# First four up projections of the feed-forward stage interleaved with the last units of softmax attention

## What was changed

The last pair of attention (`slot(PAIRS - 1, ...)`) is taken out of the loops of ScalarE and VectorE, and the three draining slots are written out on every engine, with parts of the feed-forward stage's first pair between them. TensorE runs `up(0, 0)` after the transposes of unit 62, the two halves of `up(0, 1)` around the transposes of unit 63, `up(0, 2)` between the two output products, and `up(0, 3)` after them. The first three use the bank `pQK`, the fourth `pV` and `pG`. The common wait for `soft.out_added` ahead of the feed-forward part is gone; the weights of the first tiles are loaded, subtracted and split during the last units. The buffers `f_raw_1` and `f_base_1` move out of `acc`, and `raw2` and `base2` move into it. In `soft`, `rst_read` is the counter that ScalarE raises when it has read a unit's norms out of `pQK`.

```diff
@@ -68,7 +68,7 @@
     "ones_r": 140416,
 }
 AT_SWIGLU = {
-    "wf": 0, "wf_hi_0": 4096, "wf_lo_0": 8192, "raw2": 12288, "base2": 16384, "sgn2": 20480, "wf2": 24576,
+    "wf_hi_0": 0, "f_raw_1": 4096, "f_base_1": 8192, "wf_lo_0": 12288, "wf": 16384, "sgn2": 20480, "wf2": 24576,
     "wf_hi_1": 28672, "wf_lo_1": 32768, "of_hi": 36864, "of_lo": 45056, "silu": 49152, "hid": 51200,
     "gf_hi": 80128, "gf_lo": 88320,
 }
...
-            sp.wait_ge(between.res_ready, TT)
-            load_ffn(sp, m, fw_in, fm_in, 0, 0)
...
-    raw2 = sbuf("raw2", [P, 2, D])
-    base2 = sbuf("base2", [P, 2, D])
+    raw2 = m.acc[:, 4:6, :]
+    base2 = m.acc[:, 6:8, :]
...
@@ -1525,17 +1528,16 @@
     def sync(sp):
         def pair(t, first=False):
             for p in range(2):
+                ge(sp, wf_done, 4 * t + 2 * p - 2)
                 if first and p == 1:
-                    sp.wait_ge(soft.tr_done, 4 * UNITS)
-                if not (first and p == 0):
-                    ge(sp, wf_done, 4 * t + 2 * p - 2)
-                    load_ffn(sp, m, fw_in, fm_in, t, p)
+                    sp.wait_ge(soft.k_done, UNITS - 1)
+                load_ffn(sp, m, fw_in, fm_in, t, p)
             if first:
-                sp.wait_ge(soft.wv_lo_done, PAIRS)
+                sp.wait_ge(soft.tr_done, 4 * UNITS)
             ge(sp, wf2_done, t)
             for p in range(2):
-                sp.dma_start(raw2[:, p], fw_in[bass.ds(2 * t + p, 1), :, 2, :].rearrange("o p n -> (o p) n")).then_inc(o_loaded, 16)
-                sp.dma_start(base2[:, p], fm_in[bass.ds(2 * t + p, 1), :, 2, :].rearrange("o p n -> (o p) n")).then_inc(o_loaded, 16)
+                sp.dma_start(raw2[:, p, :], fw_in[bass.ds(2 * t + p, 1), :, 2, :].rearrange("o p n -> (o p) n")).then_inc(o_loaded, 16)
+                sp.dma_start(base2[:, p, :], fm_in[bass.ds(2 * t + p, 1), :, 2, :].rearrange("o p n -> (o p) n")).then_inc(o_loaded, 16)
 
         pair(0, first=True)
         with sp.Fori(1, FP) as t:
...
@@ -1548,14 +1550,17 @@
     def gpsimd(pool):
         def difference2(t):
             pool.wait_ge(o_loaded, 64 * t + 64)
-            nc.gpsimd.tensor_tensor(raw2[:], raw2[:], base2[:], ALU.subtract).then_inc(d2_done, 1)
+            nc.gpsimd.tensor_tensor(raw2, raw2, base2, ALU.subtract).then_inc(d2_done, 1)
 
         def low2(t):
             pool.wait_ge(o_hi_done, t + 1)
             nc.gpsimd.tensor_tensor(o_lo[:], wf2[:], o_hi[:].bitcast(f32), ALU.subtract).then_inc(o_lo_done, 1)
 
-        pool.wait_ge(soft.out_added, TT * PAIRS)
-        with pool.Fori(0, FP - 1) as t:
+        difference2(0)
+        subtract_base(nc, m, pool, 1, 0)
+        pool.wait_ge(soft.out_done, 8 * PAIRS)
+        low2(0)
+        with pool.Fori(1, FP - 1) as t:
             subtract_base(nc, m, pool, t, 1)
             difference2(t)
             subtract_base(nc, m, pool, t + 1, 0)
...
-        def slot(t, u, outs=True):
-            U = 4 * t + u
+        def up(t, u, pair_banks, freed, kinds=(0, 1)):
             p, b = u // 2, u % 2
             if b == 0:
                 pe.wait_ge(w_lo_done, 2 * t + p + 1)
-            ge(pe, hid_done, U - 1)
-            for k in range(2):
+            ge(pe, hid_done, freed)
+            for k in kinds:
                 for c in range(DC):
-                    ins = mm3(nc, bank[b][k], w_hi[p][:, k, c, :], w_lo[p][:, k, c, :], xT_hi[:, c, b * SEQ:(b + 1) * SEQ],
+                    ins = mm3(nc, pair_banks[k], w_hi[p][:, k, c, :], w_lo[p][:, k, c, :], xT_hi[:, c, b * SEQ:(b + 1) * SEQ],
                               xT_lo[:, c, b * SEQ:(b + 1) * SEQ], c == 0, c == DC - 1)
-            ins.then_inc(up_done, 1)
-            if outs and u < 2:
+            if 1 in kinds:
+                ins.then_inc(up_done, 1)
+
+        def slot(t, u):
+            up(t, u, bank[u % 2], 4 * t + u - 1)
+            if u < 2:
                 output(t, u)
-            if outs and u == 3:
+            if u == 3:
                 pe.wait_ge(out_added, 8 * t)
 
...
@@ -1733,8 +1764,11 @@
         m.acc = sbuf("acc", [P, TT, D])
         m.sq_acc = sbuf("sq_acc", [P, BATCH, SEQ])
 
-        m.f_raw = [m.acc[:, 0:2, :], m.acc[:, 4:6, :]]
-        m.f_base = [m.acc[:, 2:4, :], m.acc[:, 6:8, :]]
+        def shared_ffn(name, shape, dtype=f32):
+            return nc.alloc_sbuf_tensor_at(name, shape, dtype, offset=BASE + REGION + AT_SWIGLU[name], align_bytes=LINE)
+
+        m.f_raw = [m.acc[:, 0:2, :], shared_ffn("f_raw_1", [P, 2, D])[:]]
+        m.f_base = [m.acc[:, 2:4, :], shared_ffn("f_base_1", [P, 2, D])[:]]
         m.f_sgn = m.sq_acc[:]
         m.f_loaded = [sem("f_loaded_even"), sem("f_loaded_odd")]
         m.f_d_done = sem("f_d_done")
...
@@ -1806,6 +1841,9 @@
                 after.split_low(1, 1)
                 between.output_bias(pool, 1)
                 after.run()
+                subtract_base(nc, m, pool, 0, 0)
+                subtract_base(nc, m, pool, 0, 1)
+                after.split_output(PAIRS - 1)
                 swiglu[1](pool)
 
             @block.scalar
...
@@ -1849,7 +1887,42 @@
                 after.normed_high(1)
                 after.probs_high(0)
                 after.run()
-                swiglu[2](act)
+                ffn = swiglu[2](act)
+                after.slot(PAIRS - 1, 0)
+                after.slot(PAIRS - 1, 1)
+                ffn.sign(0, 0)
+                after.slot(PAIRS - 1, 2)
+                act.wait_ge(soft.w_lo_done, HEADS - 1)
+                ffn.high(0, 0)
+                after.slot(PAIRS - 1, 3)
+                after.output_high(PAIRS - 1)
+                ffn.sign(0, 1)
+                act.wait_ge(soft.o_lo_done, PAIRS)
+                ffn.gate(0, bank[0])
+                act.wait_ge(soft.qkn_done, 2 * UNITS)
+                act.wait_ge(soft.n_done, UNITS)
+                ffn.product_high(0, 0)
+                after.softmax(LAST)
+                act.wait_ge(soft.pv_done, UNITS - 1)
+                after.gated_high(PAIRS, 0)
+                after.probs_high(LAST)
+                act.wait_ge(soft.w_lo_done, HEADS)
+                ffn.high(0, 1)
+                ffn.gate(1, bank[0])
+                ffn.product_high(0, 1)
+                act.wait_ge(soft.pv_done, UNITS)
+                after.gated_high(PAIRS, 1)
+                act.wait_ge(soft.v_done, UNITS)
+                ffn.sign2(0)
+                ffn.sign(1, 0)
+                act.wait_ge(soft.k_done, UNITS)
+                ffn.high2(0)
+                ffn.gate(2, bank[0])
+                ffn.product_high(0, 2)
+                ffn.high(1, 0)
+                ffn.gate(3, bank[1])
+                ffn.product_high(0, 3)
+                ffn.run()
 
             @block.vector
             def _(dve):
@@ -1923,7 +1996,41 @@
                 after.scaled_low(1)
                 after.probs_low(0, (0, 1))
                 after.run()
-                swiglu[3](dve)
+                ffn = swiglu[3](dve)
+                after.slot(PAIRS - 1, 0)
+                after.slot(PAIRS - 1, 1)
+                after.slot(PAIRS - 1, 2, aside=lambda: ffn.weights(0, 0))
+
+                def first_low():
+                    dve.wait_ge(soft.wv_lo_done, PAIRS)
+                    ffn.low(0, 0)
+
+                after.slot(PAIRS - 1, 3, aside=first_low)
+                after.probs_low(UNITS - 2, (2, 3))
+                ffn.weights(0, 1)
+                after.gated_low(UNITS, PAIRS, 0)
+                ffn.product(0, 0, bank[0])
+                after.maxima(LAST)
+                after.normalise(LAST)
+                ffn.product_low(0, 0)
+                after.gated_low(UNITS + 1, PAIRS, 1)
+                after.probs_low(LAST, range(ST))
+                dve.wait_ge(soft.k_done, UNITS)
+                ffn.low(0, 1)
+                ffn.product(0, 1, bank[0])
+                ffn.product_low(0, 1)
+                after.gated_low(UNITS + 2, PAIRS, 2)
+                dve.wait_ge(soft.v_done, UNITS)
+                ffn.weights(1, 0)
+                after.add_out(PAIRS, 0)
+                ffn.output_weights(0)
+                ffn.product(0, 2, bank[0])
+                ffn.product_low(0, 2)
+                after.add_out(PAIRS, 1)
+                ffn.low(1, 0)
+                ffn.product(0, 3, bank[1])
+                ffn.product_low(0, 3)
+                ffn.run()
 
             @block.tensor
             def _(pe):
@@ -1972,7 +2079,25 @@
                 after.scores(0, over_norm=True)
                 after.norms(1)
                 after.run()
-                swiglu[4](pe)
+                ffn = swiglu[4](pe)
+                after.turn(UNITS - 2, None)
+                pe.wait_ge(soft.rst_read, UNITS)
+                ffn.up(0, 0, bank[0], 0)
+                after.scores(LAST)
+                after.values(UNITS - 2, 2)
+                ffn.up(0, 1, bank[0], 1, kinds=(0,))
+                after.turn(LAST, None)
+                ffn.up(0, 1, bank[0], 1, kinds=(1,))
+                after.values(LAST, 3)
```

(154 more changed lines are left out.)

## The program it belongs to

```python
def binary(w, base):
    d = w - base
    return base + mean(abs(d)) * sign(d)

xn = layernorm(x)
q, k, v = xn @ Wq + bq, xn @ Wk + bk, xn @ Wv + bv      # per head
q, k = rmsnorm(q, gq), rmsnorm(k, gk)
attn = softmax(q @ k.T / sqrt(128)) @ v                 # per head and batch
ffn = (silu(xn @ binary(w1, m1).T) * (xn @ binary(w3, m3).T)) @ binary(w2, m2).T
x = x + attn @ Wo + bo + ffn
```

## Where the time went without the edit

| What | Value |
|---|---|
| median of 3 runs | 2735.74 us (2735.2 to 2736.25) |
| profiled execution, its own time | 2736.22 us |
| its span in the profile | 2734.4 us |
| TensorE (PE) busy | 2677.7 us, 98% |
| VectorE (DVE) busy | 1765.1 us, 65% |
| ScalarE (ACT) busy | 1752.7 us, 64% |
| GpSimd (POOL) busy | 652.3 us, 24% |

### Its profile

How to read it: one execution, slowest core, us unless ns; L and a number is a source line. 1 busy time by engine, 2 the same in 40 slices (tenths; PEclk the granted TensorE clock), 3 DMA queues, 4 the chain that set the end, 5 groups by cost and what they waited for, 6 DMA issues and landing times.

```text
span 2734.4 us, 41371 instructions
## 1 busy us (share of the span) xinstructions
PE 2677.7 (98%) x14090; PEld 2299.1 (84%) x14090; DVE 1765.1 (65%) x2672; ACT 1752.7 (64%) x2619; POOL 652.3 (24%) x399
## 2 busy tenths in 40 slices
PE   9999999999999999979999999999999999997999
PEld 6888888888888888867888888888888888876777
DVE  4455555555555555567777777777777777775665
ACT  2766666666666666648777778777778787762332
POOL 5233333333333333332011111110111111102331
PEclk9999999999999999989999999999999999999999
DMA  4111111111111111100000000000000000003221
GB/s 169 59 57 49 55 48 55 58 45 53 58 58 58 58 58 58 44 12 32 32 31 31 31 31 31 31 8 22 31 31 31 31 31 31 23 0 108 92 92 46
DMA packets 40068, 128.45 MB, mean 47 GB/s; under 512 B 5280, under 2 KB 5408, under 8 KB 39648
## 3 DMA queue, kind: packets, MB, share of 16 engines
q1 hardware_dynamic: 40032, 128.00, 13.6%
HBM read 125.88 MB, written 2.10 MB: 47 GB/s over the span
## 4 chain that ended last, share of the span: by engine, by line
PE 48%; DVE 5%; issue 1%; ACT 1%; DVEq 0%; ACTq 0%
PE pS L87 5%; PE pS L89 5%; PE pS L88 5%; PE pQK L87 5%; PE pQK L89 5%; PE pQK L88 5%; PE pS L1388 4%; PE pG L87 2%; PE pG L88 2%; PE pG L89 2%; PE pV L89 2%; PE pV L88 2%; PE pV L87 2%; PE pQK L1424 1%; DVE sq_lo L1285 1%
## 5 line engine op out<-in xcount | busy, mean ns | idle before, releaser
L87 PE MATMUL pQK<-xT_hi,w_hi 128*128 128x512 f32 x1024 | 407.6, 398 | 2.3 <-ACT rst L1185 2.3
L89 PE MATMUL pQK<-xT_hi,w_lo 128*128 128x512 f32 x1024 | 399.9, 391 | 0.0
L88 PE MATMUL pQK<-xT_lo,w_hi 128*128 128x512 f32 x1024 | 399.6, 390 | 0.0
L87 PE MATMUL pV<-wv_hi,xT_hi 128*128 128x256 f32 x1024 | 292.5, 286 | 0.0
L88 PE MATMUL pV<-wv_lo,xT_hi 128*128 128x256 f32 x1024 | 289.6, 283 | 0.0
L89 PE MATMUL pV<-wv_hi,xT_lo 128*128 128x256 f32 x1024 | 289.6, 283 | 0.0
L597 POOL TENSOR_TENSOR sq_acc<-sq_acc,sq 128x512 f32<-128x512 f32 x64 | 82.7, 1293 | 781.3 <-ACT sq L657 781.3
L1118 POOL TENSOR_TENSOR w_lo<-raw,w_hi 128x512 fp32r<-128x512 f32 x64 | 82.7, 1313 | 747.8 <-ACT w_hi L1150 747.8
L89 PEld LDWEIGHTS pQK<-xT_hi,w_lo 128*128 128x128 f32 x1024 | 192.8, 188 | 41.2
L87 PEld LDWEIGHTS pQK<-xT_hi,w_hi 128*128 128x128 f32 x1024 | 193.2, 189 | 39.6 <-issue 2.7
L735 DVE TENSOR_TENSOR pr<-pS,decay 128x512 f32<-128x512 f32 (+1 forms) x128 | 73.9, 620 | 236.0 <-PE pS L89 226.9
(11 more groups left out here) (234 smaller groups left out, 7237.6 us busy)
## 6 DMA issues: line engine op xcount, KB each, us to landing
raw<-in_w SPq DMA_DIRECT2D x32, 768.0 KB, 4.3
raw_v<-in_v SPq DMA_DIRECT2D x32, 512.0 KB, 6.1
raw_o<-in_o SPq DMA_DIRECT2D x32, 512.0 KB, 3.5
raw<-in_w SPq DMA_DIRECT2D x32, 512.0 KB, 6.1
sw<-in_sum_w SPq DMA_DIRECT2D x32, 336.0 KB, 2.9
sm<-in_sum_m SPq DMA_DIRECT2D x32, 336.0 KB, 3.3
acc<-in_fw SPq DMA_DIRECT2D x14, 512.0 KB, 3.6
acc<-in_fm SPq DMA_DIRECT2D x14, 512.0 KB, 4.4
```

What stands on the lines that cost most here:

```text
L87: nc.tensor.matmul(dst, a_hi, b_hi, start=first, stop=False)
L88: nc.tensor.matmul(dst, a_hi, b_lo, start=False, stop=False)
L89: return nc.tensor.matmul(dst, a_lo, b_hi, start=False, stop=last)
```

## On the chip

Change in run time: -0.84%.

The changed kernel takes 2712.93 us (median of 4 runs, 2712.2 to 2713.83) against 2735.99 us before (4 runs, 2735.2 to 2736.59): 23.06 us less, a ratio of 0.9916 with a 95% interval of 0.9904 to 0.9928. The prediction was 2714 us, 2709.5 to 2721.

The account below looks back on a forecast made before the run. TensorE was taken to bound the kernel, idling at the handover from attention to feed-forward. Of about 24 us there, with a 1 to 3 us wait staying, about 22 us gain: 2735.7 - 22 = 2714 us, range 2709.5 to 2721.

Parts of the forecast that it names:

- About 24 us are to be had: Last norm to second pair's first projection: 71.8 us, of which 47.7 us is TensorE work; the rest idle time and slow clock.
- The idle stretches also cost clock: TensorE at the handover: after waits, matmuls take 0.43 us instead of 0.23 us for a while.
- Each up projection is longer than any attention wait it covers: TensorE at the handover: each up projection is 24 matmuls, 5.5 us, against attention waits of 3.0 and 2.7 us.
- Two more table loads, mostly under the first half of the second up projection: ScalarE ahead of unit 63's softmax: two added loads (Silu, Exp, Silu again), mostly under `up(0, 1)`'s first half; no time given.
- One wait I expect to stay: 1 to 3 us for the addition: TensorE's second output product waits 1 to 3 us for VectorE's addition, which follows pair 1's weights and their late load.
- The sum: Whole kernel: about 24 us to be had, less the wait expected to stay, gives about 22 us gain, 2714 us.
- The later pairs keep their pace: Feed-forward pairs after the handover: their pace does not change.
- The way to the other side: Mixed ScalarE/VectorE order delays unit 63's softmax, late loads delay additions; 24 us return, near 2738 us; chance of slower 0.02.

## Afterwards

### Why the prediction was right, and which of its terms were off

**The main cause.** TensorE bounded the kernel and stood still, or ran at a slow clock, where attention hands over to the feed-forward part (the handover: from the last matmul of unit 63's norms to the first up projection of the second pair). The change took that stretch from 71.96 to 50.23 us in the profiles, 16.43 us of waiting and 5.30 us of slow matmuls; the whole kernel fell from 2735.99 to 2712.93 us. The runs split the 23 us like this:

| Kernel | us | step | handover in its trace |
|---|---|---|---|
| before | 2736.0 | | 71.96 |
| feed-forward weights ready early, TensorE and VectorE in their old order | 2722.2 | 13.9 (from 2736.1 in its own runs) | 59.60 |
| and VectorE's gated low part ahead of the probabilities | 2718.1 | 4.1 | 55.82 |
| and the up projections between the attention products (the change) | 2712.9 | 5.1 | 50.23 |

So the largest part, 13.9 us, comes from dropping the common wait and making the first weights during the last units, with no interleaving on TensorE at all. In the handover that step took away 10.42 us of waiting, nearly all of it for weights, and 1.94 us of slow matmuls. The steps are not independent. In the changed kernel VectorE's old order costs nothing (2712.8 us), because half an up projection covers it. Interleaving is therefore worth 9.4 us (2722.2 to 2712.8) where VectorE keeps its old order, and 5.1 us where it does not.

**"About 24 us are to be had."** Right. The prediction took the 71.8 us of the handover, and subtracted 192 matmuls at full pace and two groups of transposes, 47.7 us. The changed kernel's handover without its waits is 48.2 us, 0.5 us more.

**"The idle stretches also cost clock."** Right, and shown by itself. With matmuls of no use in the old waits and nothing else changed, the kernel took 2730.7 us, 5.25 us less, and the granted clock stayed at 1.00 where it had been as low as 0.78. The change's own traces give 5.3 us for this term. That the two agree so closely is in part chance, since the trace with the added matmuls has 4.26 us of its gain in the handover and 1.34 us ahead of it.

**"Each up projection is longer than any attention wait it covers."** Right: the waits of 3.0 and 2.7 us are gone, and the two of 1.5 us are down to 0.2 us each. But the 2.7 us wait was no lack of work. With two VectorE operations swapped in the kernel before, and nothing else, it fell to 0.5 us, and the time by 4.66 us to 2731.46 us (4.09 us of it in the handover). The prediction had read that row as a hole to be filled. What ended the wait was the gated low part of unit 62, which VectorE started at 2465.40 us, 3.7 us after the last of that unit's value matmuls had ended. That was itself the hint of an operation placed too late.

**"Two more table loads, mostly under the first half of the second up projection."** Here a term was mis-sized: the prediction gave these loads no time, and one of them cost about 1.5 us. The load back to Exp runs from 2458.28 to 2459.56 us, so ahead of that half, which starts at 2459.86 us, and not under it. It stands between the first product's copy and unit 63's first exponential; the softmax ended after that half, and TensorE waited 1.6 us before unit 63's transposes. With Exp in place of Silu in the first up projection, the wait fell to 0.2 us and the handover from 50.23 to 48.67 us. The time, 2711.2 us (2710.44 to 2713.28), does not stand clear of the changed kernel's by itself. The changed kernel's trace shows 1.28 us for the load and 0.02 us of idle time on either side. The Trainium skill, "ScalarE: Activation LUTs", section "What ACT_TABLE_LOAD costs", gives about 1.283 us for the load, which agrees, and a drain of about 1.38 us on top for every switch. The trace does not show that drain, and with the load gone the time from the start of ScalarE's operation before it to the start of the next was only 1.41 us shorter (0.54 us against 1.95 us); the measurement decides here.

**"One wait I expect to stay: 1 to 3 us for the addition."** It stayed with 0.2 us, so this term was mis-sized too: VectorE's addition of the first output product, which TensorE's second one needs, came only 0.2 us late. The mechanism is there. The chain that ended last in the changed kernel (start and duration in us) runs from unit 63's transposes through the load of the next pair's weights to the addition, and then to the second output product:

```profile
2464.34 1.98 PE pS L1389 x16
...
2468.44 0.34 SPq L1475
2468.88 6.48 DMA acc<-in_fm
2475.43 2.41 POOL acc L1480
2477.86 1.07 ACT sq_acc L1576
2479.01 0.27 DVE wf L1637
...
2480.43 2.40 DVE xres L1270 x4
2482.87 0.50 PE pS L87
```

That is 2482.87 - 2464.34 = 18.5 us. In the same time TensorE has the transposes and 72 matmuls, 1.75 + 72 x 0.227 = 18.1 us of work, where 1.75 us is one group of transposes and 0.227 us one matmul at full clock in the traces. Both start at the same event, so only 0.4 us could be left over, and a late or early softmax shifts both alike. In the kernel without the table loads the transposes came earlier and still no wait for the addition appeared. The prediction had not measured both from that event.

**The sum.** Predicted were about 2 us of waits that stay or are new; measured were 2.04 us (1.60 + 0.24 + 0.20). That was luck: two errors cancelled, the table load and the addition, so the total is better than its parts. The handover gave 21.73 us. Of the rest of the measured gain, 1.05 us lies ahead of the handover and is not the work of the new schedule: kernels that change nothing ahead of it reach it between 1.34 and 2.40 us earlier than the kernel before. Its cause is not known.

**"The later pairs keep their pace."** Right: from the second pair to the end it was 217.7 us before and 217.4 us after.

**The way to the other side,** that the mixed order would hold up the softmax and give the 24 us back, near 2738 us, did not come about. Its one trace is the 1.6 us.

### What to carry to other kernels

Where two stages meet at a common wait on all engines, look first at what the second stage could have ready before it, here its split weights: that was 13.9 of 23 us and needed no interleaving on the bounding engine. Then read the releaser of each remaining wait, since one that ends with a small operation queued behind others may need a swap of two lines and no filling. Two waits that hang on the same event must be compared as two durations from that event, not as two points on separately estimated clocks.

### What the runs showed of the hardware

Matmuls of no use took away what TensorE's slow clock cost: with 70 of them in the old waits, the matmuls behind the waits started every 0.23 us at a granted clock of 1.00, and the kernel took 5.25 us less. In the kernel before, matmuls start every 0.23 us at the full clock, and seven or eight of them start every 0.43 us behind each of its waits of 3.0, 2.7 and 7.7 us; behind its two waits of 1.5 us they start every 0.23 us. Behind the second pair's wait of 2.0 us both were seen: every 0.23 us in the kernel before (granted clock 1.00 from 2510 to 2520 us), and seven at 0.43 us in the kernel with two VectorE operations swapped (0.83 from 2510 to 2520 us), whose wait there was as long. In the changed kernel the matmuls behind the 1.6 us wait start every 0.23 us too, at a granted clock of 1.00. A chain of the kernel before, start and duration, behind the 2.7 us wait, shows the step from one level (1.2 GHz) to the other (2.4 GHz):

```profile
2470.14 0.43 PE pG L88
2470.57 0.25 PE pG L89
2470.82 0.23 PE pS L87
```

The Trainium skill, "TensorE: Matmul & The Clock Gate", section "Wait — 56ns, not 53.3ns?", gives 426.7 ns from start to start for 512 columns at the low level and 215.7 ns at the high one. The trace agrees at the low level (0.43 us). At the high level it has 0.227 us (24 matmuls of an output product start between 2471.63 and 2476.84 us in the changed kernel, 5.21 / 23), and the measurement decides here.
